# FFN begin of a four-batch fused block: order of the weight splits of chunks 0 to 2, and how PSUM banks of the down product are opened

**Trace summary.** One profiled execution on the slowest core, in us unless ns is written; L12 is line 12 of the kernel. 1 busy time (PEld: TensorE's weight loads), 2 busy tenths in 40 slices (PEclk: granted clock), 3 DMA queues, 4 the chain that ended last, 5 costly groups with the idle time before them and its releaser, 6 DMA issues.

```text
span 1283.1 us, 19538 instructions
## 1 busy us (share of the span) xinstructions
PE 1193.3 (93%) x6575; PEld 863.3 (67%) x6575; DVE 723.9 (56%) x1476; ACT 527.3 (41%) x1194; POOL 483.4 (38%) x541
## 2 busy tenths in 40 slices
PE   4899999999999999999999999999899999999990
PEld 3667777667777766777776687777456666666650
DVE  6966565686687678677868857554722222222220
ACT  4875221776412278542237853222333333333320
POOL 0440233462123446113353602121255555555530
PEclk8999999999999999999999999999999999999995
DMA  8012231002333000313300013632789999999847
GB/s 294 4 61 78 108 108 63 1 1 102 110 125 116 34 1 2 142 68 139 105 32 1 35 69 113 229 148 109 288 270 332 360 360 349 347 358 357 216 57 140
DMA packets 45906, 187.04 MB, mean 146 GB/s; under 512 B 6716, under 2 KB 9788, under 8 KB 31364
## 3 DMA queue, kind: packets, MB, share of 16 engines
q1 hardware_dynamic: 30964, 146.18, 30.2%
q0 software_dynamic: 14864, 39.85, 13.5%
HBM read 155.31 MB, written 34.90 MB: 148 GB/s over the span
## 4 chain that ended last, share of the span: by engine, by line
PE 73%; DVE 13%; ACT 5%; DMA 3%; issue 2%; POOL 2%; DVEq 0%; SPq 0%; POOLq 0%; ACTq 0%
PE PS L2568 14%; PE PS L1986 10%; PE PS L1988 10%; PE PS L1987 10%; PE PS L2584 4%; PE PS L2074 3%; PE PS L2588 3%; ACT P L892 3%; PE PS L2093 3%; DVE NM L1424 3%; PE PS L2558 2%; PE PS L2005 2%; DMA WRAW<-in_ffn 2%; PE PS L2385 1%; PE PS L2384 1%
## 5 line engine op out<-in xcount | busy, mean ns | idle before, releaser
L2568 PE MATMUL PS<-WE,XGT 128*128 128x384 f32 x512 | 192.7, 499 | 1.5 <-issue 1.5
L712 POOL CAST HH<-HID 128x512 fp32r<-128x512 f32 x44 | 37.3, 847 | 330.8 <-DVE HID L1792 330.8
L1019 ACT ACTIVATE WHI<-WRAW 128x1280 fp32r<-128x1280 f32 x44 | 56.0, 1273 | 226.5 <-DMA WRAW<-in_ffn 226.5
L1986 PE MATMUL PS<-XTH,WHI 128*128 128x512 f32 x352 | 141.1, 401 | 3.4 <-DVE WLO L1735 3.4
L1988 PE MATMUL PS<-XTH,WLO 128*128 128x512 f32 x352 | 138.2, 393 | 0.0
L1987 PE MATMUL PS<-XTL,WHI 128*128 128x512 f32 x352 | 137.9, 392 | 0.0
L892 ACT ACTIVATE P<-PS,NM 128x512 f32<-128x512 f32 (+3 forms) x256 | 131.9, 534 | 13.9 <-DVE NM L1424 12.9
L2568 PEld LDWEIGHTS PS<-WE,XGT 128*128 128x128 f32 x512 | 87.1, 190 | 56.7 <-issue 22.5
L1970 DVE COPY HMT<-PS 128x256 f32<-128x256 f32 x64 | 27.2, 425 | 163.8 <-PE PS L2577 159.3
L1424 DVE TENSOR_REDUCE NM<-PS 128x2 f32<-128x1024 f32 (+2 forms) x96 | 98.6, 1041 | 31.4 <-PE PS L1995 31.2
L2074 PE MATMUL PS<-ident,P 128*128 128x128 f32 x640 | 93.9, 278 | 14.8 <-ACT P L892 7.0
(11 more groups left out here) (341 smaller groups left out, 2733.1 us busy)
## 6 DMA issues: line engine op xcount, KB each, us to landing
WE<-in_we SPq DMA_DIRECT2D x64, 1152.0 KB
WRAW<-in_ffn SPq DMA_DIRECT2D x44, 1060.0 KB, 5.0
acc<-HN SPq DMA_DIRECT2D x17, 256.0 KB, 5.1
XIN<-in_x SPq DMA_DIRECT2D x4, 1024.0 KB, 6.4
out<-X SPq DMA_DIRECT2D x4, 1024.0 KB, 5.1
out<-acc POOLq DMA_DIRECT2D x1, 4096.0 KB, 23.0
hx<-HN SPq DMA_DIRECT2D x3, 1152.0 KB, 4.5
CTX<-in_ctx SPq DMA_DIRECT2D x4, 256.0 KB, 2.9
```

The costliest lines, as they stand in the source:

```text
L1019: act.activation(WHI[slot][:, 0:WD], WRAW[slot][:, 0:WD], ACT.Copy).then_inc(S["wg_hi"], 1)
L1986: pe.matmul(dst, a[0], b_[0], start=first, stop=False, **kw)
L2568: mm = pe.matmul(bank(2 + s % 2, 0, 2 * F1), XGT[s % 2][:, k, :], WE[s][:, k * 2 * F1:(k + 1) * 2 * F1], start=(k == 0), stop=(k == KC - 1))
```

**Old kernel.**

| what | us |
|---|---|
| median of 3 runs (lowest to highest) | 1283.7 (1283.13 to 1284.74) |
| the profiled execution's own time | 1284.93 |
| its span in the profile | 1283.1 |

**Computes.**

```python
gate = x @ W_gate + _lora(x, sA_gate, sB_gate, scale) + _expert_lora(x, A_gate, B_gate, w, scale)
up = x @ W_up + _lora(x, sA_up, sB_up, scale) + _expert_lora(x, A_up, B_up, w, scale)
hidden = jax.nn.silu(gate) * up
out = hidden @ W_down + _lora(hidden, sA_down, sB_down, scale) + _expert_lora(hidden, A_down, B_down, w, scale)
```

**Patch.** On ScalarE, chunk 0's down weights and chunk 1's gate and up weights are converted between the two halves of the norm, and chunk 2's ahead of chunk 1's down weights and silu. On VectorE, chunk 0's gate split stands ahead of the first turned copy, chunk 0's down split and the parts of chunk 1's split stand among the turned copies, and chunk 2's split stands ahead of chunk 1's product HID, whose down split follows it. On TensorE the clearing matmuls are removed, and the first matmul into each bank of the down product has start=True.

```diff
--- before.py
+++ after.py
@@ -1021,6 +1021,9                  act.wait_ge(S["op_ps"], 1 + NT * b + 1)
                 wg_hi(0, 0, b * N0 + 1)
 
+                def wd_hi(slot):
+                    act.activation(WHI[slot][:, WD:WSPLIT], WRAW[slot][:, WD:WSPLIT], ACT.Copy).then_inc(S["wd_hi"], 1)
+
                 def normed(t):
 
                     act.activation(XN[:, t, :], X[:, t, :], ACT.Identity, bias=sm[4][:, t:t + 1],
@@ -1035,7 +1038,11                      act.wait_ge(S["shift_ready"], 1 + 2 * b + half + 1)
                     normed(t0)
                     normed(t1)
-                    if half == 1:
+                    if half == 0:
+                        act.wait_ge(S["dn_ps"], 1 + b * NF)
+                        wd_hi(0)
+                        wg_hi(1, 1, b * N1 + 1)
+                    else:
                         act.wait_ge(S["cov_ps"], 1 + b + 1)
                         act.activation(COV[:, :], bank(0, 0, P), ACT.Copy, scale=1.0 / T).then_inc(S["cov_sb"], 1)
                     turned(t0)
@@ -1045,9 +1052,6                  act.wait_ge(S["pj_ps"], 1 + 2 * (b + 1))
                 act.activation(r8[0][:, :, :], projected[:, :, 0:E0], ACT.Exp, scale=-1.0).then_inc(S["sig_ready"], 1)
 
-                def wd_hi(slot):
-                    act.activation(WHI[slot][:, WD:WSPLIT], WRAW[slot][:, WD:WSPLIT], ACT.Copy).then_inc(S["wd_hi"], 1)
-
                 def silu(f):
                     act.wait_ge(S["gate_ps"], 1 + b * NF + f + 1)
                     act.wait_ge(S["hid_ready"], 1 + b * NF + f)
@@ -1058,14 +1062,14                      if next_loads is not None and f > 1:
                         act.wait_ge(S["up_ps"], 1 + b * NF + f)
                         wg_hi(f + 1, 1 - slot, next_loads)
-                    if not (isinstance(f, int) and f < 2):
-                        act.wait_ge(S["dn_ps"], 1 + b * NF + f - 1)
-                    wd_hi(slot)
-                    silu(f)
                     if f == 1:
                         act.wait_ge(S["up_ps"], 1 + b * NF + 1)
                         wg_hi(2, 0, next_loads)
-                wg_hi(1, 1, b * N1 + 1)
+                    if f > 1:
+                        act.wait_ge(S["dn_ps"], 1 + b * NF + f - 1)
+                    if f > 0:
+                        wd_hi(slot)
+                    silu(f)
                 for h in range(2):
                     act.wait_ge(S["lx_ps"], 1 + 2 * b + h + 1)
                     act.activation(LX1[0:RE, h, :], bank(6 + h, parts=RE), ACT.Copy).then_inc(S["lx_hi"], 1)
@@ -1727,29 +1731,43                      sig(dve.tensor_tensor(XTL[:, :, sl], bank(TURNED_BANK[t]).rearrange("p (k q) -> p k q", k=KC),
                                           XTH[:, :, sl], ALU.subtract), "xT_lo", NT * b + t + 1)
 
-                def wg_rest(n, slot):
+                def wg_begin(n, slot):
                     dve.wait_ge(S["wg_hi"], 1 + b * NF + n + 1)
-                    step.post(dve.tensor_copy(WB2H[:, :], WRAW[slot][:, WB2:WCOLS]))
-                    step.need(step.post(dve.tensor_tensor(WLO[slot][:, 0:WB1], WRAW[slot][:, 0:WB1],
-                                                          WHI[slot][:, 0:WB1], ALU.subtract)))
+                    return step.post(dve.tensor_copy(WB2H[:, :], WRAW[slot][:, WB2:WCOLS]))
+
+                def wg_part(slot, c0, c1):
+                    return step.post(dve.tensor_tensor(WLO[slot][:, c0:c1], WRAW[slot][:, c0:c1], WHI[slot][:, c0:c1],
+                                                       ALU.subtract))
+
+                def wg_end(n, slot):
                     sig(dve.scalar_tensor_tensor(out=WLO[slot][:, WB1:WD], in0=WB2H[:, :], scalar=low_rows[:, 0:1],
                                                  in1=WRAW[slot][:, WB2:WCOLS], op0=ALU.mult, op1=ALU.add),
                         "wg_lo", b * NF + n + 1)
+
+                def wg_rest(n, slot):
+                    wg_begin(n, slot)
+                    step.need(wg_part(slot, 0, WB1))
+                    wg_end(n, slot)
 
                 def wd_rest(n, slot):
                     dve.wait_ge(S["wd_hi"], 1 + b * NF + n + 1)
                     sig(dve.tensor_tensor(WLO[slot][:, WD:WSPLIT], WRAW[slot][:, WD:WSPLIT], WHI[slot][:, WD:WSPLIT],
                                           ALU.subtract), "wd_lo", b * NF + n + 1)
 
+                wg_rest(0, 0)
                 turned_rest(0)
                 shifts(b, 2, 2, 4)
                 turned_rest(1)
-                wg_rest(0, 0)
+                dve.wait_ge(S["dn_ps"], 1 + b * NF)
+                wd_rest(0, 0)
+                wg_begin(1, 1)
                 turned_rest(2)
+                wg_part(1, 0, WB1 // 2)
                 turned_rest(3)
                 if b > 0:
                     dve.wait_ge(S["lgt_ps"], 1 + b)
                     gates_begin(b - 1, bank(1, 0, NT * E1).rearrange("p (t e) -> p t e", t=NT))
+                wg_low = wg_part(1, WB1 // 2, WB1)
 
                 n = step.post(dve.memset(WX[:, :, RE:LRS], 1.0 / R0))
                 dve.wait_ge(S["sig_ready"], 1 + b + 1)
@@ -1783,17 +1801,19  
                 def chunk(f, slot, last=False):
 
-                    if not last and f > 1:
+                    if not last and f > 0:
                         wg_rest(f + 1, 1 - slot)
-                    wd_rest(f, slot)
+                    if f > 1:
+                        wd_rest(f, slot)
                     dve.wait_ge(S["sil_ready"], 1 + b * NF + f + 1)
                     dve.wait_ge(S["up_ps"], 1 + b * NF + f + 1)
                     dve.wait_ge(S["hl_ready"], 1 + b * NF + f)
                     sig(dve.tensor_tensor(HID[:, :], SIL[:, :], bank(UP_BANK.get(f, 1)), ALU.mult), "hid_ready",
                         b * NF + f + 1)
                     if f == 1:
-                        wg_rest(2, 0)
-                wg_rest(1, 1)
+                        wd_rest(1, 1)
+                step.need(wg_low)
+                wg_end(1, 1)
                 for h in range(2):
                     dve.wait_ge(S["lx_hi"], 1 + 4 * b + 2 * h + 2)
                     sig(dve.tensor_tensor(LX1[RE:P, h, :], bank(6 + h, parts=RE), LX1[0:RE, h, :], ALU.subtract),
@@ -2394,30 +2414,25                      weights(f, slot, 1)
                     lora(f, slot, 1)
 
-                def clear(*banks):
-                    for bk in banks:
-                        pe.matmul(bank(bk), zrow[:, 0:P], zrow[:, :], start=True, stop=False, skip_group_check=True)
-
                 def down_first():
                     hi, lo = WHI[0], WLO[0]
 
                     def rows_down(t, h, *w):
                         for part in w:
-                            mm = pe.matmul(bank(4 + t), h[:, t * P:(t + 1) * P], part[:, WD:WD + C], start=False,
-                                           stop=False, skip_group_check=True)
+                            mm = pe.matmul(bank(4 + t), h[:, t * P:(t + 1) * P], part[:, WD:WD + C],
+                                           start=(h is HH[0] and part is hi), stop=False, skip_group_check=True)
                         return mm
 
                     def ranks_down(h, *w):
                         for part in w:
-                            pe.matmul(bank(2, parts=LR), part[:, WAD:WAD + LR], h[:, :], start=False, stop=False,
-                                      skip_group_check=True)
+                            pe.matmul(bank(2, parts=LR), part[:, WAD:WAD + LR], h[:, :],
+                                      start=(h is HH[0] and part is hi), stop=False, skip_group_check=True)
                     pe.wait_ge(S["wd_lo"], 1 + b * NF + 1)
                     pe.wait_ge(S["hh_ready"], 1 + b * NF + 1)
                     ranks_down(HH[0], hi, lo)
                     for t in (2, 3):
                         rows_down(t, HH[0], hi, lo)
                     pe.wait_ge(S["hid_ready"], 1 + b * NF + 2)
-                    clear(4, 5)
                     for t in (0, 1):
                         rows_down(t, HH[0], hi, lo)
                     pe.wait_ge(S["hl_ready"], 1 + b * NF + 1)
@@ -2461,7 +2476,6                  weights(1, 1, 1, 1, KC)
                 lora(1, 1, 0)
                 lora(1, 1, 1)
-                clear(6, 7, 2)
                 down_first()
                 if b > 0:
                     list_step(b - 1, 0)
```

**After the run.** New time over old: 0.9951, so close to no change.

| what | before | after |
|---|---|---|
| median of 5 runs, us | 1283.7 | 1277.36 |
| lowest to highest | 1283.13 to 1284.74 | 1276.82 to 1278.21 |
| span of the profiled execution | 1283.1 | 1274.6 |

The ratio is 0.9951, with a 95% interval of 0.9938 to 0.9965: 6.3 us faster.

What follows compares the result with a forecast made beforehand. TensorE was taken to bound the kernel where the change acts. The terms -9.0 (clears and waits), +6.0 (late chunk 1 product) and +1.4 (first FFN) gave -1.6 us, so 1282.1 us, range 1278.0 to 1285.3 us.

Steps and rivals of the forecast that it cites:

- the time taken off TensorE's path: Per FFN, five clearing matmuls and two waits for split gate weights go: 2.25 us, 9.0 us in four.
- the time given back: Chunk 1's product about 1.5 us late for two row tiles, some 6 us over four FFNs; 1.4 us once besides.
- TensorE as the bound inside the FFN: Within an FFN TensorE's matmuls follow each other and its waits are short, so it bounds the kernel there.
- 1.4 for the five clears: In each FFN, removing the five clearing matmuls and the idle time before each set is worth about 1.4 us.
- 0.4 for each of two waits: In each FFN, two TensorE waits for chunk 1's and chunk 2's split gate weights vanish, 0.4 us each.
- 1.4 us once for the first FFN: First FFN: ScalarE's early conversions delay the turned copies with no router logits to keep TensorE busy; 1.4 us lost once.
- The alternative it named for the low end: If GpSimd did not hold up VectorE's subtraction in chunk 2's split, the gain would be near 6 us.
- The way to end slower that it named: GpSimd's KVT and gamma product follows HL, holding up the split's last step: another 1.2 us per FFN, about 1286.5 us.

Runs made afterwards that it cites:

- banks opened alone: Kernel before with the down product's banks opened by start=True, the five clearing matmuls gone and no split moved: 1286.8 us, ratio 1.0022.
- the product put first: Changed kernel with chunk 1's product put back ahead of chunk 2's split on VectorE: 1280.21 us, ratio 0.9975.

**Why the time fell by 6.3 us and the prediction gave 1.6.**

The main cause: before the change, TensorE in each FFN was held ahead of chunk 2's gate product by the end of chunk 2's weight split, a chain of a load (started only by chunk 0's down split), ScalarE's conversion and VectorE's split. The change starts that load 16 us earlier (9.3 us after the turned keys of the attention instead of 25.4), puts its last links ahead of chunk 1's silu and product, and lets the removed clears count. The load (SPq, its issue) and the last links before the change, in batch 2's FFN:

```profile
342.15 0.34 SPq L559 DMA_DIRECT2D WRAW<-in_ffn  x1
...
347.07 1.27 ACT L1019 ACTIVATE WHI<-WRAW 128x1280 fp32r<-128x1280 f32 x1 [0.87 <-DMA WRAW<-in_ffn]
...
351.00 0.48 DVE L1735 SCALAR_TENSOR_TENSOR WLO<-WB2H,low_rows,WRAW 128x256 fp32r<-128x256 f32 x1
...
351.54 0.50 PE L1986 MATMUL PS<-XTH,WHI 128*128 128x512 f32 x1 [0.41 <-DVE WLO L1735]
```

The same load's issue after the change:

```profile
323.69 0.34 SPq L559 DMA_DIRECT2D WRAW<-in_ffn  x1
```

The turned keys start at 316.75 us before and at 314.40 us after. Batch 2's FFN, each kernel one profile:

| kernel | us |
|---|---|
| before | 132.14 |
| banks opened alone | 132.23 |
| banks opened, chunk 0's down split early | 131.60 |
| all splits moved, clears kept | 130.76 |
| whole change | 130.25 |

So of the 1.89 us the moved splits make 1.38 (0.63 of it ahead of chunk 1's gate product, whose split ends earlier too) and the opened banks 0.51, and the opened banks without the splits make nothing. Two terms of the forecast failed, and by their size: the time taken off TensorE's path, and the time given back.

- The prediction saw TensorE as the bound inside the FFN, with short waits. That was right. The waits shown before (0.4 us twice in an FFN) looked small, but the one ahead of chunk 2 was a barrier. With the clears gone and nothing else changed it grew to 1.8 us.
- It took 2.25 us an FFN off TensorE's path: 1.4 for the five clears and 0.4 for each of two waits. That was too little, and it is one of the two terms that failed. Measured, TensorE reaches chunk 1's gate product 0.63 us sooner and the first down product 0.84 us sooner. From there to chunk 2's gate product it is 0.24 us shorter although a new wait was added that costs 1.1 us: the starts around it are 1.24 and 0.33 us apart, where they are 0.23 us apart without a wait. Together 2.8 us were removed, 11.6 us over four FFNs instead of 9.0. The clears were sized nearly right (some 1.6 us). The waits were not, because their idle time was taken for their cost: ahead of chunk 2's gate product 0.41 us were idle, but the starts stood 0.81 us apart instead of 0.23.
- It then gave back 1.5 us an FFN, 6 us in all, for chunk 1's product, which would come late because VectorE's split meets GpSimd's work. This is the other term that failed, and only in its size: the mechanism came as told, but TensorE sat idle for 0.85 us, which cost 1.1 us an FFN and 4.5 us over four. The prediction took VectorE to come second in the subtraction, as in the kernel before (2.31 us). VectorE's was issued 0.01 us ahead of GpSimd's, so it took 1.21 us, and only the short last step was held up, 1.40 us in place of 0.48. So cast and split ended 3.04 us after the cast began, not 3.5.
- It charged 1.4 us once for the first FFN, where no router logits cover the pause that the early splits make ahead of the first projection. That was right: this FFN gained 0.60 us where the next gained 1.89, 1.3 us less. With the old order put back in that one norm it gained a further 1.67 us (127.77 to 126.10), and the kernel took 1275.4 us in one run.
- The alternative it named for the low end, a gain near 6 us if the subtraction was not held up, is what came about, but partly by luck: in that sum the clears and waits were to bring 9.0 us and the late product was to cost little, while they brought 11.6 and it cost 4.5.
- The way to end slower that it named, that GpSimd's product of KVT and gamma holds up the last step of the split too, did not happen: in the profile after, that product starts at 344.13 us, behind HL, when the last step was already waiting, and the step ended at 344.46. (Its price of 1.2 us an FFN added to the 1282.1 us forecast would give 1286.9 us, not 1286.5.)
- Two small terms were left out: 0.1 us in each FFN behind chunk 2's gate product, where the first matmul behind the wait held up the next (0.50 us in place of 0.39), and 0.4 us more in the fourth FFN than in the second and third. In the kernel before, the fourth took 19.92 us to the turned LoRA rows where the second and third took 19.72 and 19.71. Its cause was not tried.

In sum the forecast missed 5 us: 2.6 us more were taken off, 1.5 less were given back, and 0.8 were left out. The four FFNs give -0.60 -1.89 -1.88 -2.28 = -6.65 us in one profile of each kernel, and the medians fell by 6.3.

**What to carry to other kernels.**

A short wait ahead of the bounding engine can be the visible end of a long chain. Before work is removed ahead of it, follow the chain back to what starts it (here a load that waits for a buffer that an unrelated split frees), because removed work otherwise turns into wait. Where two engines hold each other up, as VectorE and GpSimd did here, the order in which they arrive decides whose instruction is stretched, so a forecast should carry both orders and ask which of the two instructions the bounding engine needs. A wait is better priced by the starts around it than by its idle time, as here 0.41 us of idle time held the starts up by 0.58. A move that is free in a steady stage should be looked at separately in the first round, where the work that covered it may be missing.

**What the runs showed of the hardware.**

- TensorE's clock fell to 0.50 of full speed (1.2 of 2.4 GHz) for the 3.1 us from 133.4 to 136.5 us, 0.8 us after a wait of 1.81 us had ended, and this cost 1.6 us in the FFN. It did so behind two of four equal waits of one execution, that of the kernel with the banks opened alone. After the wait of 1.62 us ahead of the first projection, it fell in the kernels with the clears kept and with the product put first (matmuls of 216 columns 0.21 us apart instead of 0.11, and 8.3 us instead of 6.65 for the stretch to chunk 0's gate product) and not in the profiled execution of the changed kernel. With waits of 1.19 or 1.20 us inside the FFNs, in the kernel with only chunk 0's down split early, it fell in none of four. This is from one profile of each kernel.
- A start=True on the first matmul of each bank replaced the clears at no cost that shows: the first down product in the changed kernel took 0.40 us, and the next started 0.24 us behind it.
